# A graph attention kernel: one wait per four gathers, edge loads issued by GpSimd, and another order in the step tables

### What does this kernel compute?

```python
def _gat(x, src, dst, W, a_src, a_dst, b, heads, ch, concat):
    h = (x @ W).reshape(n, heads, ch)
    es = (h * a_src).sum(-1)
    ed = (h * a_dst).sum(-1)
    e = jax.nn.leaky_relu(es[src] + ed[dst], SLOPE)
    m = jax.ops.segment_max(e, dst, num_segments=n)
    w = jnp.exp(e - m[dst])
    den = jax.ops.segment_sum(w, dst, num_segments=n)
    alpha = w / den[dst]
    msg = h[src] * alpha[:, :, None]
    out = jax.ops.segment_sum(msg, dst, num_segments=n)
...
h = _gat(x, src, dst, W1, a1_src, a1_dst, b1, HEADS, HID, True)     # 4 heads of 64
h = jax.nn.relu(_layernorm(h, ln_g, ln_b))
out = _gat(h, src, dst, W2, a2_src, a2_dst, b2, 1, D_OUT, False)    # 1 head of 256
...
# relation layer
score = h[src] @ w_src + h[dst] @ w_dst + rel_e @ w_rel
alpha = jnp.exp(jax.nn.leaky_relu(score))[:, None]
msg = (h[src] + rel_e) @ weight_neighbor * alpha
agg = jax.ops.segment_sum(msg, dst, num_segments=n)
node_repr = jax.nn.relu(agg) + loop_message
```

### What was edited?

Three things. In `gat_layer`, GpSimd waits for the matmul semaphore and adds to the `passed` semaphore only ahead of every fourth gather; it then waits for the last of the four slots. In `load_edges`, the nine loads of the edges and their neighbours are issued by GpSimd after its own fills, and no longer by SyncE ahead of the stores of the projected rows. In `lay_out_steps`, VectorE makes the table of steps by tile (`steptile`) before it converts src and edge type and packs them; TensorE needs only `dst_last` for its first product and waits for `packed` ahead of the second; one block of the projection moves from before these products to behind them.

```diff
--- before.py
+++ after.py
@@ -59,7 +59,7 @@
 CHAIN = U + 1
 EARLY = 12
 SPLIT = 3 * NODE_U
-FILL = (24, 32, 34)
+FILL = (24, 31, 34)
 assert FILL[2] < NB - 2 * NCH
 
 
@@ -312,23 +312,23 @@
                 nc.gpsimd.memset(next_i[:, :], PAD_DST + 1).then_inc(s_fill, 1)
                 nc.gpsimd.iota(k.tile_no[:, :], pattern=[[1, TPR]], base=0, channel_multiplier=TPR, **io).then_inc(s_iota, 1)
                 nc.gpsimd.memset(first.xin[:, NB - 1, :], 0.0).then_inc(s_last, 1)
+                pool.wait_ge(s_fill, 5)
+                for q, src in ((1, k.a["dst"]), (0, k.a["src"]), (2, k.a["edge_type_200"])):
+                    pool.dma_start(edges[0:EFULL, q, :], src[0:EFULL * RW].rearrange("(p j) -> p j", j=RW)).then_inc(s_in, 16)
+                    pool.dma_start(edges[EFULL:ROWS, q, 0:ELAST],
+                                 src[EFULL * RW:E].rearrange("(p j) -> p j", p=1)).then_inc(s_in, 16)
+                dst_rows = k.a["dst"][0:EFULL * RW].rearrange("(p j) -> p j", j=RW)
+                with nc.allow_non_contiguous_dma(reason="one element of each partition"):
+                    pool.dma_start(prev_i[1:ROWS, :], dst_rows[:, RW - 1:RW]).then_inc(s_in, 16)
+                    pool.dma_start(next_i[0:EFULL - 1, :], dst_rows[1:EFULL, 0:1]).then_inc(s_in, 16)
+                    pool.dma_start(next_i[EFULL - 1:EFULL, :],
+                                 k.a["dst"][EFULL * RW:EFULL * RW + 1].rearrange("(p j) -> p j", p=1)).then_inc(s_in, 16)
 
             @block.sync
             def _(sp):
                 sp.dma_start(w[:, :, 0:D], k.a["L0_gnn_W1"].rearrange("(c p) n -> p c n", p=P)).then_inc(s_w, 16)
                 for m, n in enumerate(("L0_gnn_a1_src", "L0_gnn_a1_dst")):
                     sp.dma_start(av[:, m, :], k.a[n].rearrange("h c -> (h c)").partition_broadcast(P)).then_inc(s_w, 16)
-                sp.wait_ge(s_fill, 5)
-                for q, src in ((1, k.a["dst"]), (0, k.a["src"]), (2, k.a["edge_type_200"])):
-                    sp.dma_start(edges[0:EFULL, q, :], src[0:EFULL * RW].rearrange("(p j) -> p j", j=RW)).then_inc(s_in, 16)
-                    sp.dma_start(edges[EFULL:ROWS, q, 0:ELAST],
-                                 src[EFULL * RW:E].rearrange("(p j) -> p j", p=1)).then_inc(s_in, 16)
-                dst_rows = k.a["dst"][0:EFULL * RW].rearrange("(p j) -> p j", j=RW)
-                with nc.allow_non_contiguous_dma(reason="one element of each partition"):
-                    sp.dma_start(prev_i[1:ROWS, :], dst_rows[:, RW - 1:RW]).then_inc(s_in, 16)
-                    sp.dma_start(next_i[0:EFULL - 1, :], dst_rows[1:EFULL, 0:1]).then_inc(s_in, 16)
-                    sp.dma_start(next_i[EFULL - 1:EFULL, :],
-                                 k.a["dst"][EFULL * RW:EFULL * RW + 1].rearrange("(p j) -> p j", p=1)).then_inc(s_in, 16)
                 for n in range(SPLIT):
                     first.store(sp, n)
                 first.stored(sp)
@@ -613,11 +613,10 @@
                 for g in range(TPR):
                     v.tensor_scalar(begun[:, g, :], k.iota_row[0:ROWS, 0:STEPS], first_of_tile[:, g:g + 1],
                                     None, ALU.is_ge).then_inc(s_ge, 1)
-                for n in ("src", "dst", "et"):
-                    v.tensor_copy(flt[n][:, :], ints[n]).then_inc(s_dstf, 1)
+                v.tensor_copy(flt["dst"][:, :], ints["dst"]).then_inc(s_dstf, 1)
                 link(v.tensor_copy(prev_f[:, :], prev_i[:, :]))
                 link(v.tensor_copy(next_f[:, :], next_i[:, :]))
-                dve.wait_ge(s_dstf, 3)
+                dve.wait_ge(s_dstf, 1)
                 df = flt["dst"]
                 link(v.tensor_tensor(first_f[:, 1:RW], df[:, 1:RW], df[:, 0:RW - 1], ALU.not_equal))
                 link(v.tensor_tensor(first_f[:, 0:1], df[:, 0:1], prev_f[:, :], ALU.not_equal))
@@ -626,11 +625,6 @@
                 v.scalar_tensor_tensor(out=dst_last[:, :], in0=last_f[:, :], scalar=float(PAD_DST + 1),
                                        in1=df[:, :], op0=ALU.mult, op1=ALU.add).then_inc(s_dstf, 1)
 
-                link(v.scalar_tensor_tensor(out=packed[:, :], in0=flt["et"][:, :], scalar=float(SRC_END),
-                                            in1=flt["src"][:, :], op0=ALU.mult, op1=ALU.add))
-                v.scalar_tensor_tensor(out=packed[:, :], in0=first_f[:, :], scalar=float(SRC_END * ET_END),
-                                       in1=packed[:, :], op0=ALU.mult, op1=ALU.add).then_inc(s_dstf, 1)
-                link(v.memset(k.chain_cut[:, :, :, :], -BIG))
                 link(v.memset(k.block_of[:, 0:LEAD], 0))
 
                 dve.wait_ge(s_cnt, 1)
@@ -641,6 +635,14 @@
                 for g in range(TPR):
                     v.tensor_scalar(steptile[:, g, :], tile_of[0:ROWS, :], k.tile_no[0:ROWS, g:g + 1], None,
                                     ALU.is_equal).then_inc(s_sel, 1)
+                for n in ("src", "et"):
+                    v.tensor_copy(flt[n][:, :], ints[n]).then_inc(s_dstf, 1)
+                dve.wait_ge(s_dstf, 4)
+                link(v.scalar_tensor_tensor(out=packed[:, :], in0=flt["et"][:, :], scalar=float(SRC_END),
+                                            in1=flt["src"][:, :], op0=ALU.mult, op1=ALU.add))
+                v.scalar_tensor_tensor(out=packed[:, :], in0=first_f[:, :], scalar=float(SRC_END * ET_END),
+                                       in1=packed[:, :], op0=ALU.mult, op1=ALU.add).then_inc(s_dstf, 1)
+                link(v.memset(k.chain_cut[:, :, :, :], -BIG))
 
                 dve.wait_ge(s_exp, 1)
                 link(v.tensor_copy(packed_i[:, :].rearrange(halves, a=2), pair[0][:, :, 0:HALF]))
@@ -687,9 +689,11 @@
                                                 start=(g == 0), stop=(g == TPR - 1))
                 last.then_inc(s_cnt, 1)
                 project(FILL[0], FILL[1])
-                pe.wait_ge(s_dstf, 5)
+                pe.wait_ge(s_dstf, 2)
                 pe.wait_ge(s_sel, TPR)
                 for q, x in enumerate((dst_last, packed)):
+                    if q == 1:
+                        pe.wait_ge(s_dstf, 5)
                     for g in range(TPR):
                         for h in range(2):
                             last = nc.tensor.matmul(pair[q][:, h, 0:HALF], x[:, g * P:(g + 1) * P],
@@ -935,8 +939,9 @@
                     for u in range(U):
                         if u == 0:
                             pool.wait_ge(s_idx, j + 1)
-                        after(pool, s_mm, (j - RB) * U + u + 1)
-                        settled(pool, k.passed)
+                        if u % 4 == 0:
+                            after(pool, s_mm, (j - RB) * U + u + 4)
+                            settled(pool, k.passed)
                         pool.indirect_dma_start(
                             out=ring[:, r * U + u, 0:D + C], out_offset=None, in_=rows_d,
                             in_offset=bass.IndirectOffsetOnAxis(ap=idx[:, r * U + u:r * U + u + 1], axis=0)).then_inc(s_row[r], 16)
```

### What does the profiler show before the change?

The page is one execution under the profiler, slowest core; times in us unless marked ns, Lnnn a source line. Parts: engine busy times, 40 slices in busy tenths (PEclk is TensorE's granted clock), DMA queues, the critical chain, the costliest instruction groups (busy, mean ns, idle before and its releaser), DMA issues. The chain is left out here.

```text
span 3737.0 us, 79025 instructions
## 1 busy us (share of the span) xinstructions
PE 2799.6 (75%) x12202; PEld 1720.3 (46%) x12203; DVE 2710.0 (73%) x9198; ACT 2734.0 (73%) x7769; POOL 2415.8 (65%) x2514
## 2 busy tenths in 40 slices
PE   6476776767767447877878787757888888888888
PEld 4344444444444334545555555554333334444357
DVE  3577777777777856666666767686888888888875
ACT  2278787877877568998998999757666666666643
POOL 0477777777776047777777777406777777777730
PEclk8777777777677767687675767758999999999999
DMA  4444444444443145555555555345454544445442
GB/s 133 141 131 135 134 130 135 130 134 133 130 134 101 54 128 160 161 151 160 162 151 162 160 153 161 97 144 154 141 144 138 144 139 144 145 139 144 139 135 69
DMA packets 235517, 512.08 MB, mean 137 GB/s; under 512 B 65048, under 2 KB 127590, under 8 KB 235318
## 3 DMA queue, kind: packets, MB, share of 16 engines
q0 software_dynamic: 119808, 329.87, 31.7%
q1 hardware_dynamic: 111845, 176.63, 14.6%
q10 hardware_dynamic: 3664, 3.67, 0.4%
HBM read 476.02 MB, written 33.95 MB: 136 GB/s over the span
## 5 line engine op out<-in xcount | busy, mean ns | idle before, releaser
L940 POOL DMA_INDIRECT ring<-h_rows,idx x1664 | 1601.2, 962 | 731.1 <-issue 374.2
L1260 PE MATMUL sum<-ring,hot 128*128 128x264 f32 (+1 forms) x3328 | 1410.1, 552 | 38.2 <-ACT ring L1035 10.6
L1035 ACT ACTIVATE ring<-ring 128x64 f32<-128x64 f32 (+1 forms) x4160 | 1187.4, 364 | 1.4 <-issue 1.4
L1084 DVE TENSOR_TENSOR acc<-acc,sum 128x264 f32 (+1 forms) x1664 | 704.7, 423 | 483.1 <-PE sum L1260 458.3
L1754 POOL DMA_INDIRECT rows<-x_rows,idx x832 | 806.1, 969 | 360.2 <-issue 207.2
L1974 PE MATMUL sum<-rows,hot 128*128 128x458 f32 x1664 | 799.5, 593 | 169.7 <-DVE hot L1869 160.9
L1260 PEld LDWEIGHTS sum<-ring,hot 128*128 128x128 f32 x3328 | 753.7, 258 | 214.7 <-issue 60.0
L1062 DVE TENSOR_SCALAR hot<-iota_row,dst_step 128x128 f32<-128x128 f32 x1664 | 501.0, 301 | 100.9 <-PE sum L1260 78.4
L1878 DVE TENSOR_TENSOR acc<-acc,sum 128x458 f32 x832 | 523.6, 629 | 50.3 <-DVE acc L1878 21.8
L1974 PEld LDWEIGHTS sum<-rows,hot 128*128 128x128 f32 x1664 | 286.4, 196 | 419.4 <-DVE hot L1869 198.3
L1772 ACT ACTIVATE distance<-iota_row,et_step 128x200 f32<-128x200 f32 x832 | 374.7, 450 | 27.3 <-issue 13.8
(11 more groups left out here) (280 smaller groups left out, 3255.5 us busy)
## 6 DMA issues: line engine op xcount, KB each, us to landing
dlow<-dst_local_by_step SPq DMA_DIRECT2D x156, 512.0 KB
ring<-h_rows,idx POOLq DMA_INDIRECT x1664
elow<-relation_by_step SPq DMA_DIRECT2D x52, 512.0 KB
rows<-x_rows,idx POOLq DMA_INDIRECT x832, 2.8
x_rows<-xin SPq DMA_DIRECT2D x52, 128.5 KB, 2.4
x_block<-x_rows SPq DMA_DIRECT2D x52, 128.0 KB
x_and_loop_rows<-x_and_loop SPq DMA_DIRECT2D x52, 128.0 KB
h_rows<-hout SPq DMA_DIRECT2D x49, 130.0 KB, 2.1
```

Source lines behind the costliest of these rows:

```text
L940: pool.indirect_dma_start(out=ring[:, r * U + u, 0:D + C], out_offset=None, in_=rows_d, in_offset=bass.IndirectOffsetOnAxis(ap=idx[:, r * ...
L1035: last = nc.scalar.activation(ring[:, slot, o], ring[:, slot, o], ACT.Copy, scale=ring[:, slot, D + c:D + c + 1])
L1084: v.tensor_tensor(o, o, ps[u % 4][:, 0:W], ALU.add).then_inc(s_acc, 1)
L1260: nc.tensor.matmul(ps[u % 4][:, 0:W], hot[:, u, :], ring[:, r * U + u, :], start=True, stop=True).then_inc(s_mm, 1)
```

### How fast was the old version?

| | |
|---|---|
| median of 3 runs | 3731.6 us (3731.24 to 3737.43) |
| the profiled execution | 3738.84 us |
| its span | 3737.0 us |
| TensorE / VectorE / ScalarE busy | 75% / 73% / 73% |
| GpSimd busy | 2415.8 us (65%) |
| gathers of the attention loops (L940) | 1664, 962 ns each |
| first attention loop, about 135 to 1210 us | GpSimd busy 808.32 of 1075 us |
| second attention loop, about 1350 to 2385 us | GpSimd busy 784.21, ScalarE 919.70 of 1035 us |

### What did the forecast say?

The prediction took the attention loops to be bound by GpSimd's gathers and unchanged; in the set-up, 11 us from edge loads and 4 us from step tables made 15 us, a little lost to contention: 3718 us, range 3696 to 3729.

### Faster or slower?

The edit hardly moved the run time (-0.47%).

| | before | after |
|---|---|---|
| median of 5 runs each | 3733.45 us (3731.24 to 3737.43) | 3716.33 us (3712.71 to 3717.66) |
| ratio | | 0.9953, 95% interval 0.9941 to 0.9965 |
| span of the profiled execution | 3737.0 us | 3715.4 us |
| second set-up phase begins | 57.9 us | 46.6 us |
| first gather of the first attention loop | 135.02 us | 116.51 us |

The kernel became 17 us faster, 0.5%. The spans of the profiled executions differ by 21.6 us, since the execution profiled before, of 3738.84 us, lay 5.4 us above its median and the one after only 0.9 us. Where the time went is read from where the phases begin: 11.3 us were gained by the end of the first set-up phase, and 7.2 us more by the first gather.

A forecast was written before the change was run, and what follows sets the result against it.

The forecast's parts named there:

- contention: Whole kernel: a little of the 15 us saved in the set-up is lost again, giving 3718 us; not sized separately.
- The attention loops do not change: Attention loops: the 0.30 us gap belongs to the gather itself, so fewer waits and increments neither gain nor cost time.
- The rival of 3550 us: Attention loops: the increment makes the gap; three of four go, up to 370 us, perhaps 170 us left; chance 0.15.
- the one of 3748 us: Attention loops: bunched gathers lose one 0.30 us gap each batch, 31 us over 104 batches, less 15 us saved.
- The edge loads give 11 us: First set-up phase: SyncE's stores start late behind edge loads, idling TensorE 11.02 us; loads on GpSimd save about 11 us.
- The step tables give 4 us: Step tables: TensorE idles 5.88 us for `steptile`; packing, a fill and conversions leave the path ahead, saving about 4 us.
- The sum: Set-up: 11 us from edge loads plus 4 us from step tables save 15 us, a little lost: 3718 us.

### Why was the prediction right, and where its mechanism missed?

The measured change was from 3733.45 to 3716.33 us, 17.1 us faster (ratio 0.9953, 0.9941 to 0.9965). The prediction said 3718 us: 15 us saved, all of it in the set-up and a little of it lost again to contention, and nothing from the attention loops. The cause of the outcome is two stalls of TensorE in the first 135 us, one gone (11.02 us, while ScalarE's output buffers waited for stores that were held up behind three large edge loads) and one shorter (5.88 us for the table `steptile`, now 1.90). Moving only the edge loads gave ratio 0.9975 (11.0 us), reordering only the step tables 0.9979 (7.3 us), and only the coarser waits 1.0003.

1. **The attention loops do not change: right.** In 950 us of the first loop before the change GpSimd's gathers were busy 723.1 us and GpSimd idle 227.9 us, nothing else: the loop runs at the pace of the gathers. The step was to see that the gap of 0.30 us is the same in the first batch, with only an increment between two gathers, and in the rolled loop, with register arithmetic, a wait and the increment. From this it was concluded that the gap belongs to the gather. The profile after bears it out: with nothing between three of four gathers the gap is still 0.30 us, and with the coarser waits alone the kernel took 3736.79 us against 3735.39. The rival of 3550 us, by which the increment costs the gap, is refuted by that gap. So is the one of 3748 us, by which each batch of 16 gathers loses one gap more: the 47 batches of the stretch would have added 14 us to its idle time, and that is 228.6 us after the change.

2. **The edge loads give 11 us: the size right in part by luck, the mechanism wrong.** The prediction read TensorE's stall of 11.02 us and SyncE's first store at 27.02 us, and said that the stores came late because SyncE was busy issuing loads. With only the three small loads of each row's neighbours moved away (`prev_i`, `next_i`) SyncE issued the first store at 18.59 us, and nothing was gained: ratio 0.9999, TensorE stood for 7.98 us, and the stores landed 11.0 to 15.0 us after their issue. The stores were stuck behind data. Three loads of 111 rows, 333 packets of 3584 bytes, had on average 2.2 packets in flight, and took 24.7 us, until 33.1 us. No store issued behind them that the trace gives landed before that, ScalarE has only 7 output buffers, and TensorE stops. With each load cut into 96 and 15 rows, still on SyncE and ahead of the stores, the packets were through in 9.4 us, and the kernel took 3725.95 us against 3737.71, ratio 0.9964. This is the cause of the first two thirds of the gain. On GpSimd the same loads do not suffer from it: after the change their bytes moved in 189 packets, 8.7 us from first to last with 8.1 in flight. So the change happened to remove the real cause along with the supposed one, and the wrong reason gave the right number. The Trainium skill (DMA: Bandwidth & Descriptors, "Why a DMA increments its semaphore by 16 and not by 1") says that a DMA issued by SyncE runs on the largest count of engines up to 16 that divides its rows. Worked out from this, that is 3 for 111 rows and 16 for the 128 rows of a store, which must then also pass through the 3 busy ones. The packets in flight agree: 2.2 on average and, but for an instant, 3 at most for 111 rows; 7.8 on average and up to 15 for 96 and 15 rows. The packet records do not name their engine.

   The net of 11.3 us in the phase is a sum of three: 11.0 us of stall; about 2 us because the two blocks after the stall no longer run at the half clock (the granted clock was 0.50 there, and the third block began 4.45 us after the first, where two blocks take 2.22 us later on); and 1.6 us lost at the start, where the loads of x by ScalarE were issued until 13.5 and not 11.8 us, and the first product came at 15.32 us and not at 13.74. The last term may be the contention that the prediction allowed for; of the half clock behind the stall it said nothing. These two nearly cancel, so the net stayed near the 11 us.

3. **The step tables give 4 us: the mechanism right, the term too small.** The prediction had TensorE start its products earlier because VectorE makes `steptile` before it packs. It sized this by TensorE's idle time alone, and that did shrink by 3.98 us, from 5.88 to 1.90 us. The second set-up phase became 7.2 us shorter. The rest is two terms that were left out. In the pause of 5.88 us the granted clock fell from 1.00 to 0.50, and the first products behind it ran at that clock, so the 28 matmuls of `dst_last` took 12.27 us; with a pause of 1.90 us the clock stayed at 1.00 and they took 10.02. The kernel with only the step tables reordered shows the same (a wait of 1.69 us, then 10.02 us). And the block of the projection that moved behind the products filled 1.1 us of a later wait, for `first_step`, which fell from 1.47 to 0.36 us. Together 3.98, 2.25 and 1.1 us are 7.3.

4. **The sum.** 11 and 4 us were said, 11.3 and 7.2 us are in the profiles, 17.1 us in the medians; and the range was 3696 to 3729. The prediction started from 3731.6 us, the median of three runs of the kernel before, so it forecast 13.6 us and missed by 3.5 us, about the 3.2 us left out of the step tables. That 3718 us lies only 1.7 us from the measured 3716.33 is in part chance: the median of five runs of the kernel before is 3733.45 us, 1.85 us above that start.

Left open: why the loads of x take longer to issue when the edge loads are spread widely. They were issued until 13.5 to 13.6 us with the loads on GpSimd and with those cut on SyncE alike, and until 11.8 to 12.4 us in the kernels whose large loads were as before, a difference of 1.1 to 1.8 us. No run takes it apart.

### What carries over to other kernels?

When a transfer is late, look at how long it takes from issue to landing before blaming the engine that issues it; and look at the row counts of what stands ahead of it in the same queue. A load of 111 rows held up the stores behind it until it was cut into 96 and 15. Where the gap between two instructions was the same with much and with little in it, taking instructions out of it gave nothing. And a stall of TensorE can cost more than its length: behind those of 11.02 and 5.88 us the products ran at the half clock and took about 2 us longer each time, behind one of 1.90 us they did not. Price that as well where the profile shows it.

### What did the runs show of the hardware that was not expected?

- Three loads of 111 rows of 3584 bytes on SyncE's queue took 24.7 us with 2.2 packets in flight; as 96 and 15 rows they took 9.4 us with 7.8 in flight. Stores behind them landed after 6.4 us in the middle (issued from 27.02 us) or 13.9 us (issued from 18.59 us), and after 2.3 us once the loads were cut.
- The time that a DMA's issue took on SyncE told of what was ahead in the queue and not of the DMA: the same load of one row took 8.93 us to issue behind the large loads and 0.57 us without them.
- A gather of 128 rows took GpSimd 0.95 us and 0.30 us of gap, with nothing, one increment, or arithmetic, a wait and an increment between two.
- A pause of TensorE of 5.88 us brought the granted clock to 0.50, one of 1.90 us did not, in the same place of the program. The 28 products behind it took 12.27 and 10.02 us. With 5.99 and 1.69 us in two other kernels it was the same.
